# Splitting a normalisation between ScalarE and VectorE, starting a sum on TensorE, and a store begun by ScalarE

### Which function is being tuned?

```python
# end of layer 2, with the update network's last sum: h = x + update
layer2 = (h - mu) * rsqrt(var + 1e-05) * ln_g + ln_b
x = x + layer2
h = maximum(layernorm(x), 0.0)          # starts layer 3
h0 = h
for _ in range(16):                     # layer 3
    nb = segment_sum(norm * h[row], col, N)
    h = 0.9 * nb + 0.1 * h0
x = x + h
h = maximum(layernorm(x), 0.0)          # starts layer 4
...
```

### What was edited?

In the dense pass the tile that held the new x and the normalised h side by side becomes two tiles, `x2` and `y0`. ScalarE normalises tiles 0 to 3 of a batch, and VectorE tiles 4 to 7: a subtraction of the mean before it waits for the root, and a clamp at zero with the multiplication by the reciprocal after it. In the first round VectorE's addition of the own value and its scaled copy is dropped, and TensorE adds both by two more products with the identity. In the middle rounds the store of the round's last tile is issued by ScalarE, which computes it, and no longer by SyncE.

```diff
 K = 4
+SHARE = 4
 HALF = J // 2
...
         Z = sb("Z", [P, WZ])
-        s_turn_v, s_turn_p, s_turn_s = (nc.alloc_semaphore(name=f"{e}_turns") for e in ("vector", "pool", "sync"))
+        s_turn_v, s_turn_p, s_turn_s, s_turn_a = (nc.alloc_semaphore(name=f"{e}_turns")
+                                                  for e in ("vector", "pool", "sync", "scalar"))
         s_w = sem("weights_loaded")
...
             ln = sb("d1_ln", [P, K, J, D], F32, p0)
-            yx = sb("d1_yx", [P, K, J, 2 * D], F32, p0)
+            x2 = sb("d1_x2", [P, K, J, D], F32, p0)
+            y0 = sb("d1_y0", [P, K, J, D], F32, p0)
             st = sb("d1_st", [P, 2, J, 6], F32, p0)
...
                 "d1_po_full", "d1_h_ready"))
-            s_sl, s_one, s_mv, s_sd, s_rn, s_ln, s_x2, s_mv2, s_sd2, s_rn2, s_y0 = map(sem, (
+            s_sl, s_one, s_mv, s_sd, s_rn, s_ln, s_x2, s_mv2, s_sd2, s_rn2, s_y0, s_yn = map(sem, (
                 "d1_slots", "d1_ones", "d1_stats", "d1_root", "d1_scale", "d1_ln_ready", "d1_x2_ready", "d1_stats2",
-                "d1_root2", "d1_scale2", "d1_y0_ready"))
+                "d1_root2", "d1_scale2", "d1_y0_by_vector", "d1_y0_by_scalar"))
             s_own1, s_own2, s_own3, s_own4, s_own5 = map(sem, (
...
                         after(sp, s_y0, b + 1)
-                        sp.sem_inc(s_turn_s)
-                        sp.dma_start(rows_of(x2n_t, 0, b), yx[:, h, :, D:2 * D]).then_inc(s_st[h], 16)
+                        after(sp, s_yn, b + 1)
+                        sp.sem_inc(s_turn_s)
+                        sp.dma_start(rows_of(x2n_t, 0, b), x2[:, h]).then_inc(s_st[h], 16)
                         for t in y_t:
-                            sp.dma_start(rows_of(t, 0, b), yx[:, h, :, 0:D]).then_inc(s_st[h], 16)
+                            sp.dma_start(rows_of(t, 0, b), y0[:, h]).then_inc(s_st[h], 16)
                     skewed(sp, (6, store_e), (2, load_x), (-2, load), (7, store), (0, load_h0), (-2, load_turned))
...
                         act.wait_ge(s_st[h], 48 * n)
-                        ln_norm(act, b, yx[:, h, :, D:2 * D], yx[:, h, :, 0:D], rn2[:, h], s_rn2, ACT.Relu
-                                ).then_inc(s_y0, 1)
+                        after(act, s_rn2, b + 1)
+                        for j in range(SHARE):
+                            last = A.activation(y0[:, h, j, :], x2[:, h, j, :], ACT.Relu,
+                                                scale=rn2[:, h, 0, j:j + 1], bias=rn2[:, h, 1, j:j + 1])
+                        last.then_inc(s_yn, 1)
                     skewed(act, (0, turned(0)),
...
                     own1, own2, own3, own4, own5 = (Own(dve, s_own1, 1), Own(dve, s_own2, 1), Own(dve, s_own3, 2),
-                                                    Own(dve, s_own4, 1), Own(dve, s_own5, 1))
+                                                    Own(dve, s_own4, 1), Own(dve, s_own5, 2))
                     V.memset(eaT[D:D + 1], 1.0).then_inc(s_one, 1)
...
                         dve.wait_ge(s_st[h], 48 * n)
-                        V.tensor_tensor(yx[:, h, :, D:2 * D], xs[:, h], ln[:, h], ALU.add).then_inc(s_x2, 1)
+                        V.tensor_tensor(x2[:, h], xs[:, h], ln[:, h], ALU.add).then_inc(s_x2, 1)
 
...
                         after(dve, s_x2, b + 1)
-                        after(dve, s_rn2, b - 3)
+                        after(dve, s_y0, b - 3)
                         after(dve, s_mv2, b)
-                        ln_stats(dve, own4, b, yx[:, h, :, D:2 * D], st[:, 1], mv2[:, h], s_mv2)
+                        ln_stats(dve, own4, b, x2[:, h], st[:, 1], mv2[:, h], s_mv2)
 
                     def scale2(b, n, h):
-                        after(dve, s_y0, b - 3)
+                        after(dve, s_yn, b - 3)
+                        after(dve, s_mv2, b + 1)
+                        dve.wait_ge(s_st[h], 48 * n)
                         own5.step(b)
-                        ln_scale(dve, own5, b, mv2[:, h], rn2[:, h], s_sd2, s_rn2)
+                        c = slice(SHARE, J)
+                        v = y0[:, h, c, :]
+                        own5.add(V.tensor_tensor(v, x2[:, h, c, :], mv2[:, h, c, 0:1].to_broadcast([P, J - SHARE, D]),
+                                                 ALU.subtract))
+                        after(dve, s_sd2, b + 1)
+                        own5.do(V.reciprocal(rn2[:, h, 0, :], rn2[:, h, 2, :]))
+                        own5.end()
+                        V.scalar_tensor_tensor(out=rn2[:, h, 1, 0:SHARE], in0=mv2[:, h, 0:SHARE, 0], scalar=-1.0,
+                                               in1=rn2[:, h, 0, 0:SHARE], op0=ALU.mult, op1=ALU.mult).then_inc(s_rn2, 1)
+                        V.scalar_tensor_tensor(out=v, in0=v, scalar=0.0,
+                                               in1=rn2[:, h, 0, c].unsqueeze(2).to_broadcast([P, J - SHARE, D]),
+                                               op0=ALU.max, op1=ALU.mult).then_inc(s_y0, 1)
                     skewed(dve, (3, scale), (3, evict(1)), (2, add(0)), (4, scale2), (2, stats), (3, update),
...
             cs = sb("r0_c", [P, K, J, D], F32, p5)
-            cy = sb("r0_cy", [P, 2, J, D], F32, p5)
             ys = sb("r0_y", [P, K, J, D], F32, p5)
...
                 quad("d3_z_stored"), quad("d3_out_stored"))
-            s_ix, s_ms, s_ck, s_cy, s_cu, s_ss, s_up, s_y, s_own, s_v, s_cr, s_zv, s_zo = map(sem, (
-                "r0_rows_set", "r0_masks_set", "r0_start_term", "r0_start_sum", "r0_start_added", "r0_sums", "r0_summed", "r0_values", "r0_vector",
+            s_ix, s_ms, s_ck, s_cu, s_ss, s_up, s_y, s_own, s_v, s_cr, s_zv, s_zo = map(sem, (
+                "r0_rows_set", "r0_masks_set", "r0_start_term", "r0_start_added", "r0_sums", "r0_summed", "r0_values", "r0_vector",
                 "r0_vector_first", "r0_carry", "r0_first_values", "r0_first_stored"))
...
                     def load_own(b, n, h):
-                        after(sp, s_cy, b - 3)
+                        after(sp, s_cu, b - 3)
                         sp.sem_inc(s_turn_s)
...
                     def start(b, n, h):
-                        after(pe, s_cy, b + 1)
+                        pe.wait_ge(s_yo[h], 16 * (n + 1))
+                        after(pe, s_ck, b + 1)
                         after(pe, s_y, b - 1)
                         for g in range(2):
-                            last = T.matmul(pu[h % 2][g][:], ident[:], cy[:, h % 2, 4 * g:4 * g + 4, :],
-                                            start=True, stop=False)
+                            c = slice(4 * g, 4 * g + 4)
+                            T.matmul(pu[h % 2][g][:], ident[:], yo[:, h, c, :], start=True, stop=False)
+                            last = T.matmul(pu[h % 2][g][:], ident[:], cs[:, h, c, :], start=False, stop=False)
                         last.then_inc(s_cu, 1)
...
                         act.wait_ge(s_cx[h], 16 * n)
-                        after(act, s_cy, b - 3)
+                        after(act, s_cu, b - 3)
                         for j in range(J):
...
 
-                    def start_sum(b, n, h):
-                        after(dve, s_ck, b + 1)
-                        after(dve, s_cu, b - 1)
-                        V.tensor_tensor(cy[:, h % 2], cs[:, h], yo[:, h], ALU.add).then_inc(s_cy, 1)
-
                     def finish(b, n, h):
...
                         V.tensor_tensor(ot[:, h], zt[:, h], xo[:, h], ALU.add).then_inc(s_o, 1)
-                    skewed(dve, (1, finish), (1, start_sum), (-3, scale), (-3, bias), (-4, add), (1, sums))
+                    skewed(dve, (1, finish), (-3, scale), (-3, bias), (-4, add), (1, sums))
                     finish_round(dve, first, s_cr, 1, zx[:, 0:D], s_zv, pc)
...
                                 sp.dma_start(slots_of(to, ROWS, b)[:, 0:J - 1, :], cols(H, b)[:, 0:J - 1, :]
-                                             ).then_inc(s_st, 16)
-                                after(sp, s_s, r * NB + b + 1)
-                                sp.sem_inc(s_turn_s)
-                                sp.dma_start(slots_of(to, ROWS, b)[:, J - 1, :], cols(H, b)[:, J - 1, :]
                                              ).then_inc(s_st, 16)
...
                             last.then_inc(s_s, 1)
+                            if is_last(b):
+                                after(act, s_s, r * NB + b + 1)
+                                act.sem_inc(s_turn_a)
+                                act.dma_start(slots_of(y_t[1 - odd], ROWS, b)[:, J - 1, :], v[:, J - 1, :]
+                                              ).then_inc(s_st, 16)
                         after(act, s_ss, r * NB)
```

### What did one profiled run look like?

How to read it: one execution, slowest core, us unless ns; L and a number is a source line. 1 busy time by engine, 2 the same in 40 slices (tenths; PEclk the granted TensorE clock), 3 DMA queues, 4 the chain that set the end, 5 groups by cost and what they waited for, 6 DMA issues and landing times. The chain is left out here.

```text
span 11827.1 us, 140168 instructions
## 1 busy us (share of the span) xinstructions
PE 6800.9 (58%) x20914; PEld 4245.2 (36%) x20914; DVE 6394.1 (54%) x24157; ACT 4285.6 (36%) x14616; POOL 8536.5 (72%) x8690
## 2 busy tenths in 40 slices
PE   4688667966665655656566555555555556672000
PEld 4566666654432322333233333333233233351000
DVE  6577896889744444444444444444444444575443
ACT  5698676978522222222222222222222222372000
POOL 6675765747677777777777777777777777776777
PEclk7665667977777777777777777877877777895555
DMA  7998885668754444444444444444444444573221
GB/s 249 306 252 241 273 277 167 221 216 284 224 156 126 116 115 113 118 113 117 114 113 119 113 117 114 116 116 113 119 113 116 115 114 118 154 234 113 67 64 55
DMA packets 970284, 1804.49 MB, mean 153 GB/s; under 512 B 412878, under 2 KB 423548, under 8 KB 970061
## 3 DMA queue, kind: packets, MB, share of 16 engines
q1 hardware_dynamic: 687725, 1384.14, 34.7%
q0 software_dynamic: 282336, 418.19, 16.4%
HBM read 1070.12 MB, written 738.89 MB: 153 GB/s over the span
## 5 line engine op out<-in xcount | busy, mean ns | idle before, releaser
L365 POOL DMA_INDIRECT r_g<-y_t,idx_s x5768 | 5541.9, 961 | 1948.8 <-issue 1842.5
L1945 DVE SCALAR_TENSOR_TENSOR F<-r_g,scan_s,F 128x96 f32<-128x96 f32 x5488 | 1768.5, 322 | 3980.2 <-DMA r_g<-y_t,idx_s 3092.7
L2074 ACT ACTIVATE H<-r_pu,kc_e 128x96 f32 (+1 forms) x5474 | 1340.2, 355 | 5541.9 <-PE r_pu L2046 5508.0
L2046 PE MATMUL r_pu<-r_S,ident 128*128 128x384 f32 x2688 | 1730.1, 791 | 2807.1 <-DVE r_S L1947 2807.1
L2046 PEld LDWEIGHTS r_pu<-r_S,ident 128*128 128x128 f32 x2688 | 675.4, 277 | 3555.8 <-DVE r_S L1947 3222.5
L1947 DVE SCALAR_TENSOR_TENSOR r_S<-r_S,scan_s,r_g 128x96 f32<-128x96 f32 x5488 | 1718.5, 313 | 0.5
L2028 PE MATMUL r_pu<-H,ident 128*128 (+2 forms) x2744 | 1530.3, 649 | 91.4 <-DMA r_c<-c_t 85.7
L2029 PE MATMUL r_pu<-r_c,ident 128*128 128x384 f32 (+1 forms) x2744 | 1348.5, 579 | 0.0
L2028 PEld LDWEIGHTS r_pu<-H,ident 128*128 128x128 f32 x2744 | 775.9, 283 | 765.8 <-issue 655.5
L2029 PEld LDWEIGHTS r_pu<-r_c,ident 128*128 128x128 f32 x2744 | 668.1, 243 | 560.5 <-issue 361.9
L2335 PE MATMUL e_pc<-e_S,B 128*128 128x96 f32 x2 | 0.7, 474 | 1057.1 <-DVE e_o L2379 1057.1
(11 more groups left out here) (329 smaller groups left out, 11914.9 us busy)
## 6 DMA issues: line engine op xcount, KB each, us to landing
r_c<-c_t SPq DMA_DIRECT2D x686, 384.0 KB, 4.0
y_t<-H SPq DMA_DIRECT2D x672, 384.0 KB
r_g<-y_t,idx_s POOLq DMA_INDIRECT x5880
kv_t<-n_kv SPq DMA_DIRECT2D x49, 776.0 KB, 6.5
y_t<-d_yx SPq DMA_DIRECT2D x98, 384.0 KB
agg_t<-e_S SPq DMA_DIRECT2D x49, 416.0 KB, 4.5
x1s_t<-e_xb SPq DMA_DIRECT2D x50, 384.0 KB, 4.8
h_t<-e_h SPq DMA_DIRECT2D x50, 384.0 KB, 5.3
```

What stands on the lines that cost most here:

```text
L365: G.indirect_dma_start(out=to(j), out_offset=None, in_=table, in_offset=bass.IndirectOffsetOnAxis(ap=idx_s[:, h, j:j + 1], axis=0)).then_i ...
L1945: own.add(V.scalar_tensor_tensor(out=F[:, 0:D], in0=g[:, j, :], scalar=scan_s[:, h, j, 1:2], in1=F[:, 0:D], op0=ALU.mult, op1=ALU.add))
L2046: last = T.matmul(pu[h % 2][g][:], ident[:], S[:, h % 2, 4 * g:4 * g + 4, :], start=False, stop=True)
L2074: last = A.activation(v[:, j, :], pu[h % 2][j // 4][:, j % 4, :], ACT.Copy, scale=k[:, j, 0:1])
```

### What were the times without the change?

| stretch, us | length | TensorE | VectorE | ScalarE | GpSimd | clock | DMA share | GB/s |
|---|---|---|---|---|---|---|---|---|
| 600 to 1000 (dense pass) | 400 | 341.78 | 306.25 | 364.28 | 291.31 | 0.61 | 0.91 | 253 |
| 2700 to 2800 (first round) | 100 | 69.74 | 91.75 | 81.47 | 77.75 | 0.77 | 0.89 | 284 |
| 4200 to 10000 (middle rounds) | 5800 | 3413.97 | 2511.22 | 1220.55 | 4321.10 | 0.78 | 0.41 | 115 |
| whole span | 11827 | 6800.9 | 6394.1 | 4285.6 | 8536.5 | | | 153 |

### Faster or slower?

New time over old: 0.9981, so close to no change.

| | time, median us | runs | ratio to before, 95% interval |
|---|---|---|---|
| before | 11812.93 (11800.56 to 11827.19) | 27 | |
| changed | 11788.61 (11777.90 to 11798.39) | 27 | 0.9981 (0.9975 to 0.9987) |

The account below looks back on a forecast made before the run. ScalarE was taken as the dense pass's fullest engine, with GpSimd and TensorE close behind, and gathers as the first round's pace. Savings of 45, 5 and 6 us sum to 56 us, giving 11750 us, range 11705 to 11790.

Parts of the forecast that it names:

- ScalarE's share of the dense pass: Dense pass: four of eight normalising activations leave ScalarE for VectorE; 11.2 us a batch in place of 12.1, 45 us less.
- The relief of the DMA engines: Dense pass: the split tile turns 384-byte pieces of three stores into 3 KB ones, relieving a DMA share of 0.91.
- The first round: First round: GpSimd's gathers set the pace, so most of the dropped addition's 47 us stays hidden; 5 us for shorter gathers.
- The middle rounds: Middle rounds' ends: last tile's store off SyncE's queue brings the first values' store 0.45 us forward, 14 times: 6 us.
- The rival that was named: Dense pass: VectorE, with 1.1 us more a batch and waits for ScalarE's roots, limits at 12.6 us a batch: 11820 us.

### Why was the prediction wrong?

**The main cause.** 56 us less were forecast, and 24 us less were measured. The dense pass gained nearly what it was to gain, 42 us of 45, and an untouched stage behind it, the second layer's gathers, gave most of it back. The step that failed is that the forecast adds up the three changed stages and puts every untouched stage at nothing, without a reason. The new normalisation adds 32 instructions to VectorE's program ahead of the loop of the second layer's gathers. Moved by 32, that loop stands still at seven of its turns, VectorE waiting about 4 us each time for nothing that the trace shows (28.8 us in all), and in each of these standstills a packet of the instruction queue begins 2.2 us before VectorE goes on. With the dense pass changed alone, that pass became 42 us shorter, the untouched stage 37 us longer, and the time stayed (ratio 0.9999). With 31 instructions that do no work added to the kernel before at this place, the kernel became 34 to 40 us slower (ratio 1.0029), its stage 24 us longer, and 61 packets of instructions were fetched in the stage, as with the new dense pass, in place of 26. That rules out what a faster dense pass leaves behind as the source of the fetches and of the standstills. With the loop of the changed kernel moved by another 223 instructions, to 255 behind its old place, 28 packets were fetched, the standstills were gone and the kernel took 11747 us, ratio 0.9947. The stage became only 14 us shorter by that (747.5 us in place of 761.4, and 735.6 in the kernel before), so it does not account for the whole step from the changed kernel's ratio of 0.9981.

So much of the place of a loop is measured: moving this one, of 327 instructions, by 31 brought 33 packets more on the instruction queue in 500 us (by 32 in the changed kernel, 35 more in the whole stage), and moving it by 255 did not (11 packets in 500 us in place of 12). Which places bring fetches and which do not, no run shows beyond these four.

**ScalarE's share of the dense pass: right, its pace partly by luck.** Forecast were 11.2 us a batch and 45 us less. Measured were 11.26 us a batch and 42 us less. VectorE's two instructions were estimated at 0.55 us each and took 0.556. What stops the pass at this pace is GpSimd, which waits for nobody and needs 11.27 us for eight scatters, each 1104 ns in place of 1030. Before, it waited 38.7 of 400 us for ScalarE. The forecast had GpSimd at 10.7 us a batch and chose 11.2 between that and the old 12.1; that the scatters would lengthen was not in it. The relief of the DMA engines that it named was small by their busy share (0.91 to 0.87), and the two tiles were not tried without the split work, so their part in the 42 us is not known.

**The first round: right in its mechanism, too small by far.** The step was that GpSimd's gathers and not VectorE set the pace, and that they would shorten a little, for 5 us. Gathers do set it, before and after, but without VectorE's addition one takes 995 ns in place of 1052. With this part alone the round took 549.3 us against 577.4: 28 us. In the time it was 0.9983 (0.9974 to 0.9992), about 20 us. The duration of a gather was taken as nearly fixed, though the trace of the kernel before gave it as 1052 ns here and as 940 ns at a round's end. It is not: in the kernel before, the gathers that overlap the dropped addition took 1315 ns and those that overlap none of VectorE's 0.95 us additions took 962.

What in such an addition lengthens a gather that runs beside it, no run shows.

**The middle rounds: wrong.** The step was that ScalarE, in place of SyncE, issues the store of a round's last tile, so that the first values' store behind it, issued about 0.45 us earlier in each round, would bring the next round's first gather forward by as much, 6 us in all. The store does go out earlier, 1.40 us after the round's last addition begins on VectorE in place of 1.92 us. The first gather does not: in rounds at whose end no loop turns it mostly comes 4.8 us after that point, and 4.66 in the kernel before. Where the loop turns, ScalarE's next index copies mostly come at 5.1 us in place of 3.3 to 3.5, and the gather at 6.3 in place of 5.7. The timeline of the changed kernel at such an end:

```profile
6662.10 0.35 ACTq L2092 DMA_DIRECT2D y_t<-H  x1
6662.25 0.42 SPq L1998 DMA_DIRECT2D y_t<-zs  x1
6663.42 2.06 SPq L1982 DMA_DIRECT2D r_c<-c_t  x4
6665.96 0.20 ACT L2070 COPY idx_s<-row_e 128x8 int32<-128x8 int32 x1 [3.97 <-issue]
6666.06 0.21 ACT L2072 COPY scan_s<-scan 128x24 f32<-128x24 f32 x1
```

and of the kernel before:

```profile
6675.89 0.34 SPq L1976 DMA_DIRECT2D y_t<-H  x1
6676.28 0.45 SPq L1986 DMA_DIRECT2D y_t<-zs  x1
6677.48 1.84 SPq L1966 DMA_DIRECT2D r_c<-c_t  x4
6677.66 0.20 ACT L2058 COPY idx_s<-row_e 128x8 int32<-128x8 int32 x1 [2.16 <-issue]
```

ScalarE's idle time ahead of its copies is 3.97 us in place of 2.16. The change moved a DMA issue from SyncE onto the engine that sets the next gather's indices. The issue itself takes 0.35 us; what makes the rest of the delay was not settled. In all the store is worth nothing that can be measured: with this part alone the kernel took 11836.58 us beside 11833.81 (ratio 1.0001), and the 14 rounds 7038.7 us beside 7036.7 and 7038.5. Which landing holds the first gather in the other rounds was not tried.

**The sum.** 45 + 5 + 6 = 56 us were forecast and 24 measured. The missing term is the untouched stage behind the dense pass: 26 us longer in the changed kernel's trace, 25 to 31 us with the old store of the last tile, 37 us with the dense pass changed alone. The undersized gain of the first round (23 to 28 us in place of 5) covered part of it, and the 6 us of the middle rounds were nothing. The pieces do not close exactly: with the old store the traces give 42 + 23 - 28 = 37 us, with 28 as the middle of 25 to 31, and the times gave 26. A trace is one execution, and the 11 us between stay open. The rival that was named, VectorE as the dense pass's limit at 12.6 us a batch, did not come: VectorE was busy 356 of 400 us. The changed kernel's own trace has a first round of 571.9 us, where the kernels with the same first round and dense pass took 554.9 and 552.1. In it, 140 gathers overlap an addition of VectorE and take 1219 ns, in place of 1065 for 141 with the first round changed alone, and the others take 965: the additions that are left met the gathers worse. Why they did so in that execution stays open.

### What carries over to other kernels?

A change to one stage also moves the code of every later stage on that engine (here from instruction 2562 to 2594 of VectorE). Compare the untouched stages first, and look at the instruction queue's packets stage by stage: here a number that more than doubled in an untouched stage, 61 in place of 26, went with a loop of 327 instructions that stood still for 4 us at seven turns, and 224 instructions without work ahead of it brought the number to 28 and took the standstills away. Where GpSimd issues without a gap, its instruction's duration is the pace of the stage, and it was no constant here: a gather took 995 ns in place of 1052 when VectorE ran one addition less beside it, though GpSimd waited 1.8 of 300 us for another engine.

### What did the runs show of the hardware?

- A loop of 327 VectorE instructions ran without extra fetches with its start at instruction 2562 or 2817, and with a standstill of about 4 us at seven turns with it at 2593 and 2594. The instruction queue moved 61 packets in the whole stage in place of 26 (2562) and 28 (2817), and one of them began in each standstill, 2.2 us before its end.
- GpSimd's indirect DMA took 944 ns (median) in the middle rounds with VectorE 0.43 busy. In the first round it took 995 and 1052 ns without and with one more addition of 0.95 us a batch on VectorE: 1315 ns where it overlapped that addition, and 962 where it overlapped none of that length. In the dense pass a scatter took 1030 and 1104 ns with VectorE 0.77 and 0.89 busy.
- The kernel before itself had medians of 11806 and 11834 us in the two groups, a difference larger than the whole effect of the change. Only times of one group were set against each other. The middle rounds differ in the same way, 7036.7 to 7039.7 us in the first group and 7022.2 to 7022.9 in the second, with ScalarE's store or without.
